# Three stack buffers and another instruction order in a fused token, attention and feed-forward kernel

## The chip, the cores and the metric

The kernel runs on one core of a Trainium2 chip. The core has five engines with a queue of instructions each: TensorE (PE), VectorE (DVE), ScalarE (ACT), GpSimd (POOL) and SyncE (SP), which here only issues DMAs. Each queue runs in order, and the engines meet only through semaphores. The metric is the device time of one execution in microseconds.

## The reference

The input `x` is 16 batches of 128 features by 250 positions, in float32. Three layers follow each other, each on rows of 256 numbers:

```
emb   = x^T w_emb^T + b_emb                       (250 x 256 per batch)
gates = softmax(relu(emb w1^T + b1) w2^T + b2)
h     = layernorm(emb + emb * gates) * gamma + beta
n     = layernorm(h)
c     = n W_dkv^T                                 (latent, 128 wide)
score = causal(q_lat c^T / 4),  16 heads of 16    (q_lat from n W_dq^T W_uq^T k_eff)
h     = h + concat_heads(softmax(score) c v_eff)
n2    = layernorm(h)
xq    = round(n2 / s1),  s1 = max|n2| / 127       (one scale over all of n2)
g     = gelu((xq w1q^T + b1) * s1 * sw1)
gq    = round(g / s2),   s2 = max|g| / 127        (one scale over all of g)
out   = h + (gq w2q^T + b2) * s2 * sw2
```

The two global maxima cut the work: no first-layer product can start before the last batch's `n2` is there, and no second-layer product before the last gelu.

## The kernel before

`attention` works through the 16 batches in a software pipeline. `schedule(step)` (L94) calls, 20 times, a `step(p0, p1, p2, p3, p4)` for each engine, where `p0` is the newest batch and `p4` that of four steps ago; a step lists by hand the order in which this engine handles its tasks of the five batches. An engine's step need not lie at the same time as another's with the same number. The order of tasks in these lists, the waits in front of each task, and the number of buffers set the order of all work.

A batch goes this way. PE makes the hidden layer (`hidden`, two pairs of column blocks), the gate's logits (`logit`, two halves) and the embedding rows (`embedding_rows`); VectorE and ScalarE make the gate, the product and the normalised `h` (`gate_max`, `gate`, `gated`, `gated_moments`, `centred`, `normalise`, `norm1_moments`, `norm1`). PE turns the rows (`norm_t`) and makes the latent, the queries and the keys (`latent`, `queries`, `keys`, `value_rows`).

Queries and keys are float32, but the products of the scores run in bf16. So each is cut into three bf16 parts whose sum is the number: ScalarE copies the product as the first part (`first_part`, L487), VectorE subtracts it (`split`, L721), ScalarE copies the rest as the second part (`second_part`), and GpSimd makes the third (`third_part`, L405). The parts lie in one buffer, `parts`. The DMA queue of SP copies them into the rows of `q_stack` and `k_stack`, six terms each (`stacked`, L328), so that one matmul of 96 rows gives the sum of the six products. These are twelve copies of 128 KB per batch. There are two of each stack, and batch n uses the one of its parity. Before the twelve copies of batch n the queue waits until every shifted score of batch n-2 has been computed:

```python
wait(sp, s_shift_mm, (n - 1) * HEADS)
```

`scores(b, g)` (L1006, four groups of four heads) waits for all twelve and fills the one score buffer `ps_s`; VectorE takes the masked maxima of each group (`maxima`, L729). PE turns the negated maxima (`maxima_t`), VectorE writes them into further rows of `q_stack` (`max_row`, `max_rows`), and `shifted` (L1029) computes each head's scores again with the maximum already subtracted, turned, into one of two banks of `ps_t`; ScalarE's `exponentials` make probabilities of them, and PE sums them up with the values (`attend`, `attended_rows`). `attention_rows`, `residual` and `residual_moments` on VectorE end the layer. Two PSUM banks, `bank_a[0]` and `bank_a[1]`, are shared by hidden layer, embedding, logits, normalised rows, latent, queries, keys and values; the waits at the head of these PE tasks keep them apart.

In the first steps ScalarE also rounds the feed-forward weights (`rounded_weights`, `integer_weights`, four instructions).

`feed_forward` (L1161) first makes the integers of the 8 blocks of 500 rows: block 0 on VectorE (`first_integers`), the others on GpSimd. PE turns a block (`transposed`), VectorE copies it out of PSUM (`turned`), and `first_layer` runs over 4 super blocks of two blocks and 8 column blocks; ScalarE makes the gelu, and VectorE reduces the range of two column blocks at a time (`ranges`). After the global scale, ScalarE and VectorE round the gelu to integers, VectorE casts them to bf16 (`first_pieces` for block 0, in four pieces; `second_integers` for the halves of the others), PE runs the second layer, GpSimd adds the bias to the 16 residuals, VectorE makes the 16 results (`results`), and SP writes each out with one DMA.

The functions that the change touches:

Of the kernel before, what the change touches and what calls it, by code (L numbers as in the profile page):

```python
# [43 lines left out]
HEADS = 16  # L44
# [15 lines left out]
MAX_ROWS = 2 * MAX_HEADS  # L60
EPS = 1e-5
# [12 lines left out]
class Batch:  # L74


    def __init__(self, n):
        self.n, self.parity = n, n % 2
# [50 lines left out]
def attention(nc, whole, sem, x, w_emb, w_emb_t, b_emb, b_emb_row, w1_t, b1, w2_t, b2, gamma, beta, w_dq, w_uq_t,  # L129
              w_dkv_t, w_uk, w_uv, w_o_t, f_w1_t, f_b1, f_w2_t, f_b2,  # L130
              h2, n2_rows, n2_absmax, ident, ident_bf, ones, f_w1q, f_w2q, f_b1_col, f_b2_row, w_range):
    with ExitStack() as ctx:
# [38 lines left out]
        y_norm = sb("y_norm", [TT, TILES, DIM])  # L171
# [5 lines left out]
        q_stack = [sb(f"q_stack{i}", [P, HEADS, COLS], BF16) for i in range(2)]  # L177
        k_stack = [sb(f"k_stack{i}", [P, HEADS, COLS], BF16) for i in range(2)]
# [3 lines left out]
        masked = sb("masked", [TT, GH, TILES, SEQ], BF16)  # L182
# [96 lines left out]
        s_stack = [sem(f"s_stack{i}") for i in range(2)]  # L279
# [19 lines left out]
        N_CONST, N_PICK, N_PAD, N_PARTS, N_HX = 15, 4, 3, 8, 3  # L299
# [5 lines left out]
        def _(sp):  # L305
# [22 lines left out]
            def stacked(b, side, part, there):  # L328

                wait(sp, there[side], b.n + 1)  # L330
                for t in range(TERMS):
                    if (Q_PART, K_PART)[side][t] == part:
                        stack = (q_stack, k_stack)[side][b.parity]
                        sp.dma_start(stack[t * HEAD_DIM:(t + 1) * HEAD_DIM, :, :],
                                     parts[:, side, part, :, :]).then_inc(s_stack[b.parity], 16)

            for n in range(BATCHES):
                b = Batch(n)

                wait(sp, s_shift_mm, (n - 1) * HEADS)  # L340
                stacked(b, 1, 0, s_part1)
                stacked(b, 1, 1, s_part2)
                stacked(b, 0, 0, s_part1)
                stacked(b, 0, 1, s_part2)
                stacked(b, 1, 2, s_part3)
                stacked(b, 0, 2, s_part3)

        @block.gpsimd
        def _(pool):
# [30 lines left out]
            for i in range(2):  # L380
# [29 lines left out]
            def step(p0, p1, p2, p3, p4):  # L410
                if p2:
                    third_part(p2, 1)
                    third_part(p2, 0)
                if p1:
                    inverse_root(p1, 1)
                if p0:
                    inverse_root(p0, 0)
                if p4:
                    inverse_root(p4, 2)

# [4 lines left out]
        def _(act):  # L425
# [105 lines left out]
            def step(p0, p1, p2, p3, p4):  # L531
                if p0:
                    hidden(p0, 0)
                if p4:
                    attended(p4, 1)
                if p0:
                    hidden(p0, 1)
                if p3:
                    exponentials(p3, 0, 2)
                if p2:  # L540
                    value_rows(p2)
                if p3:
                    exponentials(p3, 2, 2)
                if p1:
                    norm1(p1)
                if p3:
                    exponentials(p3, 4, 2)
                if p1:
                    norm_t(p1)
                if p3:  # L550
                    exponentials(p3, 6, 2)
                if p0:
# [3 lines left out]
                    if p0.n == 3:  # L556
                        rounded_weights(1)
                if p3:
                    exponentials(p3, 8, 2)
                if p1:  # L560
                    latent(p1)
# [4 lines left out]
                if p3:  # L566
                    exponentials(p3, 10, 2)
                if p1:
                    first_part(p1, 1)
                if p3:  # L570
                    attended(p3, 0)
                    exponentials(p3, 12, 2)
                if p1:
                    second_part(p1, 1)
                    first_part(p1, 0)
                if p3:
                    exponentials(p3, 14, 2)
                if p1:
                    second_part(p1, 0)
                if p4:  # L580
                    norm2(p4)
# [5 lines left out]
        def _(dve):  # L587
# [85 lines left out]
            def gated(b):  # L673
# [3 lines left out]
                wait(dve, s_y_norm, 2 * b.n)  # L677
# [16 lines left out]
            def centred(b):  # L694

                wait(dve, s_h1, 2 * b.n)
                for t in range(TILES):
                    dve.scalar_tensor_tensor(out=y_norm[:, t, :], in0=y_gated[:, t, :], scalar=mv[:, 0, t, 0:1],
# [818 lines left out]
```

## Time and profile before

| what | value |
|---|---|
| median of 3 runs | 694.44 us (692.05 to 696.11) |
| profiled execution | 694.56 us, span 692.8 us |
| busy: PE, weight loads, DVE, ACT, POOL | 514.7, 398.8, 462.2, 329.4, 127.7 us |
| attention, feed-forward | up to about 583 us, from there to the end |
| granted TensorE clock, mean | 0.861 |
| copies into the stacks | 192 of 128 KB |

The span is the time from the first to the last instruction, and the profiled execution lasts 1.8 us longer. Busy time is the sum over an engine's instructions; matmuls overlap each other, so a busy PE is not one at its peak. A row of the timeline gives the start, the duration, the engine, the line and what is written from what, and in brackets how long the engine had been idle and whose end released it.

### The profile page before, as it was taken

The numbers are of one execution on the slowest core, as the hardware profiler recorded it, in microseconds if no ns is written. First come the engines' busy times: TensorE is split into PE (matmuls) and PEld (weight loads), VectorE is DVE, ScalarE is ACT, GpSimd is POOL, SyncE is SP. The second block draws the span as 40 slices with busy tenths as digits, with TensorE's granted clock in tenths as the row PEclk, the third lists the DMA queues.
The fourth block names the chain that finished last, engine by engine and source line by source line (L and its number), as shares of the span: only waits on it lengthen the run. The fifth ranks groups of instructions, "written<-read, shape, count | busy, mean of one in ns | idle before, by whom it ended". The sixth has DMA issues, their size and how long they took to land. (4 is left out here: it accounts for less than half of the span.)

```text
span 692.8 us, 11983 instructions
## 1 busy us (share of the span) xinstructions
PE 514.7 (74%) x3854; PEld 398.8 (58%) x3854; DVE 462.2 (67%) x1789; ACT 329.4 (48%) x661; POOL 127.7 (18%) x169
## 2 busy tenths in 40 slices
PE   3865879696877969696969696877849483885782
PEld 2643657575666748575757575665737362331682
DVE  5163848395857667585859495857768384688991
ACT  0213437273636445463736363635437163586850
POOL 6002101020202011120202020202111011700950
PEclk8787889798989888898989798989888697798897
DMA  9307243443616070707153343617072500000132
GB/s 275 116 1 91 45 47 50 44 59 35 77 17 91 2 92 1 92 19 75 30 63 51 42 61 33 80 13 92 2 93 33 60 1 2 0 1 0 35 105 99
DMA packets 38640, 36.81 MB, mean 53 GB/s; under 512 B 3862, under 2 KB 38067, under 8 KB 38579
## 3 DMA queue, kind: packets, MB, share of 16 engines
q1 hardware_dynamic: 37602, 35.00, 35.1%
q10 hardware_dynamic: 976, 1.05, 0.5%
q8 instruction: 32, 0.52, 0.4%
q14 instruction: 30, 0.24, 0.2%
HBM read 6.77 MB, written 4.10 MB: 16 GB/s over the span
## 5 line engine op out<-in xcount | busy, mean ns | idle before, releaser
L472 ACT ACTIVATE probs<-ps_t 125x375 f32<-125x375 f32 x256 | 117.0, 488 | 190.7 <-PE ps_t L1046 188.3
L735 DVE CUSTOM_DVE_ANT_0 masked<-ps_s,causal 125x125 bf16<-125x125 f32 x256 | 58.8, 288 | 136.0 <-PE ps_s L1017 135.5
L1016 PE MATMUL ps_s<-k_stack,q_stack 96*125 96x125 bf16 x256 | 57.3, 253 | 102.0 <-DMA q_stack<-parts 102.0
L397 POOL TENSOR_TENSOR rstd<-var_eps,minus_half 125x2 f32<-125x2 f32 x48 | 32.8, 693 | 463.0 <-DVE var_eps L692 322.6
L1016 PEld LDWEIGHTS ps_s<-k_stack,q_stack 96*125 96x125 bf16 x256 | 39.9, 159 | 111.5 <-DMA q_stack<-parts 97.4
L739 DVE CUSTOM_DVE_ANT_0 masked<-ps_s,causal 125x250 bf16<-125x250 f32 x256 | 91.3, 413 | 0.0
L1042 PE MATMUL ps_t<-q_stack,k_stack 112*125 112x250 bf16 x256 | 76.9, 301 | 4.1 <-issue 2.3
L950 PE MATMUL bank_a<-w_sb,hid_t 128*125 128x256 f32 x256 | 79.9, 468 | 0.0
L1046 PE MATMUL ps_t<-diagonal,ident_bf 125*125 125x250 bf16 x256 | 74.8, 292 | 0.0
L950 PEld LDWEIGHTS bank_a<-w_sb,hid_t 128*125 128x125 f32 x256 | 58.6, 241 | 14.1 <-issue 3.8
L1017 PE MATMUL ps_s<-k_stack,q_stack 96*125 96x250 bf16 x256 | 59.2, 311 | 0.0
L1044 PE MATMUL ps_t<-q_stack,k_stack 112*125 112x125 bf16 x256 | 59.2, 231 | 0.0
L1062 PE MATMUL ps_y<-probs,values 125*32 125x250 f32 (+1 forms) x1024 | 55.1, 333 | 0.2
L1042 PEld LDWEIGHTS ps_t<-q_stack,k_stack 112*125 112x125 bf16 x256 | 38.2, 149 | 12.9 <-issue 8.2
L1296 ACT ACTIVATE gelu<-ps_h,bias,columns 128x1000 f32<-128x1000 f32 x32 | 35.5, 1191 | 16.1 <-PE ps_h L1439 15.9
L918 PE MATMUL bank_a<-x_sb,w_hx 128*128 128x250 f32 x128 | 35.5, 404 | 8.0 <-DVE w_hx L617 6.4
L1347 DVE TENSOR_REDUCE g_absmax<-gelu 128x1 f32<-128x2000 f32 (+1 forms) x17 | 35.3, 2108 | 9.2 <-ACT gelu L1296 8.9
L1017 PEld LDWEIGHTS ps_s<-k_stack,q_stack 96*125 96x125 bf16 x256 | 41.4, 162 | 0.1
L407 POOL TENSOR_TENSOR parts<-rest,parts 128x500 bf16<-128x500 f32 x32 | 36.0, 1125 | 27.9 <-ACT parts L496 27.9
L1062 PEld LDWEIGHTS ps_y<-probs,values 125*32 125x32 f32 x1024 | 27.2, 109 | 24.2 <-issue 10.5
L1044 PEld LDWEIGHTS ps_t<-q_stack,k_stack 112*125 112x125 bf16 x256 | 38.4, 150 | 4.0
L1439 PE MATMUL ps_h<-x_t,f_w1q 128*128 128x500 bf16 x128 | 33.7, 412 | 8.1 <-DVE x_t L1342 7.9
(159 smaller groups left out, 1027.9 us busy)
## 6 DMA issues: line engine op xcount, KB each, us to landing
k_stack<-parts SPq DMA_DIRECT2D x96, 128.0 KB, 4.8
q_stack<-parts SPq DMA_DIRECT2D x96, 128.0 KB, 6.7
out<-h SPq DMA_DIRECT2D x16, 250.0 KB
n_rows<-f_w_t SPq DMA_DIRECT2D x2, 1024.0 KB
x_sb<-x SPq DMA_DIRECT2D x2, 750.0 KB, 9.9
n_rows<-w_t ACTq DMA_DIRECT2D x1, 512.0 KB, 3.5
w_sb<-w_t SPq DMA_DIRECT2D x1, 512.0 KB
x_sb<-x SPq DMA_DIRECT2D x1, 375.0 KB, 8.8
```

Source lines behind the costliest of these rows:

```text
L407: pool.tensor_tensor(parts[:, side, 2, :, 0:SEQ], rest[:, side, :, :], parts[:, side, 1, :, 0:SEQ], ALU.subtract).then_inc(s_part3[side], 1)
L472: act.activation(probs[g % 2][:, :, j, :], ps_t[0:TT, h % 2, 0:3 * TT], ACT.Exp, scale=HEAD_DIM ** -0.5).then_inc(s_exp, 1)
L735: dve.tensor_tensor_reduce(masked[:, j, 0, 0:TT], ps_s[0:TT, 0, j * TT:(j + 1) * TT], causal[:, TT:SEQ], 1.0, LOWEST, ALU.add, ALU.max, sc ...
L739: dve.tensor_tensor_reduce(masked[:, j, 1, :], ps_s[0:TT, 1 + j // 2, j % 2 * SEQ:(j % 2 + 1) * SEQ], causal[:, :], 1.0, LOWEST, ALU.add, ...
L918: mm = pe.matmul(hid_bank[pair][:, k * SEQ:(k + 1) * SEQ], w_hx[:, h * P:(h + 1) * P], x_sb[:, b.n, :], start=True, stop=True)
L950: mm = pe.matmul(logit_bank[0:TT, t * DIM:(t + 1) * DIM], hid_t[:, c, t * TT:(t + 1) * TT], w2_sb[:, c, :], start=False, stop=(c == HC - 1 ...
L1016: pe.matmul(ps_s[0:TT, 0, j * TT:(j + 1) * TT], q[:, 0:TT], k[:, 0:TT], start=True, stop=True)
L1017: mm = pe.matmul(ps_s[0:TT, 1 + j // 2, j % 2 * SEQ:(j % 2 + 1) * SEQ], q[:, TT:SEQ], k[:, 0:SEQ], start=True, stop=True)
L1042: pe.matmul(ps_t[0:TT, h % 2, TT:3 * TT], k[:, 0:TT], q[:, 0:SEQ], start=True, stop=False, skip_group_check=True)
L1044: pe.matmul(ps_t[0:TT, h % 2, 0:TT], k[:, TT:SEQ], q[:, TT:SEQ], start=False, stop=False, skip_group_check=True)
L1046: pe.matmul(ps_t[0:TT, h % 2, 0:SEQ], ident_bf[0:TT, 0:TT], diagonal[:, :, :], start=False, stop=True, skip_group_check=True).then_inc(s_s ...
L1062: mm = pe.matmul(ps_y[SLOT * j:SLOT * (j + 1), col + t * TT:col + SEQ], values[b.parity][:, t, h, :], p, start=(t == 0), stop=(t == TILES ...
```

## The change

The stacks get a third buffer: batch n uses buffer n mod 3, the copies wait for the shifted scores of batch n-3, and the semaphore of a stack counts by threes. `y_norm` goes: the centred rows are written to `y_gated` in place, and `gated` waits for `s_h1` in place of `s_y_norm`. `masked` is stored without its unused part.

The task lists of PE, ScalarE, VectorE, GpSimd and SP get another order. On PE a step now begins with the queries; the latent moves from the end of one step to the next one; embedding rows come behind the latent and the keys behind the embedding; the two hidden pairs come later, with a group of scores and a head between them. On SP the queries' six copies come before the keys'. The banks are dealt out anew: queries and embedding rows in `bank_a[1]`, keys and latent in `bank_a[0]`, and the waits that protect the banks follow. `maxima_t` and `shifted` wait for other counts of `s_exp` and `s_max_row`.

In the feed-forward part VectorE makes the integers of blocks 0 and 1 (`FIRST = 2`), GpSimd those from block 2 on; the second block of the next super block is turned after column block 2 instead of 3 (PE) or 4 (VectorE); and GpSimd's additions wait until VectorE has made five casts (the four pieces of block 0 and the first half of block 1).

The diff, cut to its core (the new task lists of ScalarE, VectorE and PE are written one task behind the other, without their `if`s; the old lists stand in the functions above):

```diff
+STACKS = 3
...
-        self.n, self.parity = n, n % 2
+        self.n, self.parity, self.third = n, n % 2, n % STACKS
...
-        qk_bank = [bank_a[0], bank_a[1]]
+        qk_bank = [bank_a[1], bank_a[0]]
...
-        emb_bank = bank_a[0]
+        emb_bank = bank_a[1]
...
-        latent_bank = bank_a[1]
+        latent_bank = bank_a[0]
...
             def stacked(b, side, part, there):
+                wait(sp, s_shift_mm, (b.n - STACKS + 1) * HEADS)
                 wait(sp, there[side], b.n + 1)
...
-                wait(sp, s_shift_mm, (n - 1) * HEADS)
-                stacked(b, 1, 0, s_part1)
-                stacked(b, 1, 1, s_part2)
-                stacked(b, 0, 0, s_part1)
-                stacked(b, 0, 1, s_part2)
-                stacked(b, 1, 2, s_part3)
-                stacked(b, 0, 2, s_part3)
+                    stacked(p0, 0, 0, s_part1)
+                    stacked(p0, 0, 1, s_part2)
+                    stacked(p0, 0, 2, s_part3)
+                    stacked(p0, 1, 0, s_part1)
+                    stacked(p0, 1, 1, s_part2)
+                    stacked(p0, 1, 2, s_part3)
...
             # GpSimd, the step (before: third_part(p2, 1), third_part(p2, 0), roots of p1, p0, p4)
+                    inverse_root(p1, 0)
                     inverse_root(p1, 1)
                     inverse_root(p4, 2)
+                    third_part(p1, 0)
+                    third_part(p1, 1)
...
             # ScalarE, first_part and the new order of the step
-                wait(act, s_stack[1 - b.parity], 16 * STACK_DMAS * ((b.n + 1) // 2))
+                wait(act, s_stack[(b.n - 1) % STACKS], 16 * STACK_DMAS * ((b.n - 1) // STACKS + 1))
...
+  second_part(p2, 1), hidden(p0, 0), exponentials(p3, 0, 1), hidden(p0, 1), exponentials(p3, 1, 2), attended(p4, 1),
+  exponentials(p3, 3, 1), value_rows(p2), exponentials(p3, 4, 2), norm1(p1), exponentials(p3, 6, 2), norm_t(p1),
+  exponentials(p3, 8, 2), gate(p0), first_part(p1, 0), exponentials(p3, 10, 2), attended(p3, 0),
+  exponentials(p3, 12, 1), second_part(p1, 0), latent(p1), exponentials(p3, 13, 1), norm2(p4), first_part(p1, 1),
+  exponentials(p3, 14, 2)
...
             # VectorE, the new order of the step
+  attention_rows(p4, 0), maxima(p2, 0), gate_max(p0), residual(p4), maxima(p2, 1), residual_moments(p4),
+  minus_maxima(p2, 0), split(p1, 0), maxima(p2, 2), gated(p0), max_row(p2, 0), max_rows(p2, 0), split(p1, 1),
+  gated_moments(p0), maxima(p2, 3), centred(p0), minus_maxima(p2, 1), normalise(p0), norm2_range(p4),
+  norm1_moments(p0), attention_rows(p3, 1), max_row(p2, 1), max_rows(p2, 1)
...
             # PE: hidden, embedding_rows, latent, queries, value_rows
                 if pair == 0:
-                    wait(pe, s_rest[1], b.n - 1)
-                    wait(pe, s_hid[0], 2 * (b.n))
+                    wait(pe, s_y_gated, 2 * (b.n))
                 if pair == 1:
-                    wait(pe, s_rest[0], b.n - 1)
-                    wait(pe, s_y_gated, 2 * (b.n))
+                    wait(pe, s_rest[1], b.n - 1)
+                    wait(pe, s_gate_exp, 2 * (b.n))
...
-                wait(pe, s_gate_exp, 2 * (b.n + 1))
+                wait(pe, s_rest[0], b.n)
+                wait(pe, s_hid[0], 2 * (b.n + 1))
...
-                wait(pe, s_n1t, b.n + 1)
+                wait(pe, s_gate_exp, 2 * min(b.n + 2, BATCHES))
+                wait(pe, s_rest[1], b.n)
...
-                wait(pe, s_y_gated, 2 * min(b.n + 2, BATCHES))
-                wait(pe, s_rest[0], b.n)
+                wait(pe, s_n1t, b.n + 1)
...
-                wait(pe, s_rest[1], b.n + 1)
+                wait(pe, s_y_gated, 2 * min(b.n + 2, BATCHES))
+                wait(pe, s_rest[0], b.n + 1)
...
             # PE, the new order of the step
+  queries(p2), shifted(p4, 10, 2), attend(p4, 1), scores(p3, 2), shifted(p4, 12, 1), latent(p2), embedding_rows(p1),
+  shifted(p4, 13, 1), maxima_t(p3, 0), keys(p2), attend(p4, 2), shifted(p4, 14, 2), hidden(p0, 0), scores(p3, 3),
+  shifted(p3, 0, 1), hidden(p0, 1), shifted(p3, 1, 1), attend(p4, 3), shifted(p3, 2, 1), value_rows(p2),
+  shifted(p3, 3, 2), logit(p0, 0), attended_rows(p4, 1), shifted(p3, 5, 1), maxima_t(p3, 1), attended_rows(p4, 0),
+  scores(p2, 0), logit(p0, 1), shifted(p3, 6, 2), norm_t(p1), attend(p3, 0), shifted(p3, 8, 1), scores(p2, 1),
+  shifted(p3, 9, 1)
...
+FIRST = 2
...
-            for m in range(1, BLOCKS):
-                pool.wait_ge(f_first, 2) if m == 1 else pool.wait_ge(f_ints, m - 1)
+            for m in range(FIRST, BLOCKS):
+                pool.wait_ge(f_first, 2 * FIRST - 1) if m == FIRST else pool.wait_ge(f_ints, m - FIRST)
...
             pool.wait_ge(g_scale_s, 4)
+            pool.wait_ge(g_q, converted(1, 0))
...
-                    if s + 1 < SUPERS and h in (0, 4):
-                        turned(2 * (s + 1) + h // 4)
+                    if s + 1 < SUPERS and h in (0, 2):
+                        turned(2 * (s + 1) + h // 2)
...
-                    if s + 1 < SUPERS and h in (0, 3):
-                        transposed(2 * (s + 1) + h // 3)
+                    if s + 1 < SUPERS and h in (0, 2):
+                        transposed(2 * (s + 1) + h // 2)
```

## Rows read from the trace of the kernel before

**Rows 1.** The list of waits, whole span: total us, times, longest us.
```profile
PE ps_s L1016 <- DMA q_stack<-parts: 102.0, 16, 8.6
DVE masked L735 <- PE ps_s L1017: 135.5, 35, 10.0
```

**Rows 2.** PE's timeline, starts of `scores(b, 0)`: start us, us, [idle <-releaser].
```profile
68.42 0.34 PE L1016 MATMUL ps_s<-k_stack,q_stack 96*125 96x125 bf16 x1 [7.47 <-DMA q_stack<-parts]
...
94.93 0.36 PE L1016 MATMUL ps_s<-k_stack,q_stack 96*125 96x125 bf16 x1 [4.62 <-DMA q_stack<-parts]
...
292.20 0.37 PE L1016 MATMUL ps_s<-k_stack,q_stack 96*125 96x125 bf16 x1 [6.21 <-DMA q_stack<-parts]
...
324.17 0.37 PE L1016 MATMUL ps_s<-k_stack,q_stack 96*125 96x125 bf16 x1 [6.33 <-DMA q_stack<-parts]
...
486.69 0.36 PE L1016 MATMUL ps_s<-k_stack,q_stack 96*125 96x125 bf16 x1 [6.14 <-DMA q_stack<-parts]
...
517.71 0.37 PE L1016 MATMUL ps_s<-k_stack,q_stack 96*125 96x125 bf16 x1 [6.91 <-DMA q_stack<-parts]
...
547.10 0.36 PE L1016 MATMUL ps_s<-k_stack,q_stack 96*125 96x125 bf16 x1 [8.63 <-DMA q_stack<-parts]
```

**Rows 3.** PE's timeline inside one step: head 15, last rows, latent.
```profile
276.76 0.27 PE L1046 MATMUL ps_t<-diagonal,ident_bf 125*125 125x250 bf16 x1
...
285.39 0.60 PE L1075 MATMUL bank_a<-ident,y_t 128*125 128x128 f32 x4
...
299.84 1.01 PE L971 MATMUL bank_a<-n_t,w_dkv_sb 128*128 128x250 f32 x4
```

**Rows 4.** Timeline of the SP queue, first copies of that step.
```profile
277.06 3.32 SPq L334 DMA_DIRECT2D k_stack<-parts  x5
```

**Rows 5.** Windows: us, busy PE, PEld, DVE, ACT, POOL, PEclk, DMA share, GB/s.
```profile
265.15:297.01 31.86, 25.65 (x213) 20.64 (x211) 22.88 (x106) 16.05 (x38) 4.58 (x7) 0.89 0.42 51
...
278.00:284.00 6.00, 6.00 (x51) 4.71 (x52) 5.80 (x25) 4.99 (x13) 1.10 (x1) 1.00 0.99 129
284.00:290.00 6.00, 1.99 (x14) 1.30 (x12) 2.80 (x11) 1.46 (x3) 0.89 (x2) 0.89 1.13 126
290.00:297.01 7.01, 4.81 (x25) 4.40 (x26) 2.95 (x18) 0.97 (x2) 0.00 (x0) 0.61 0.08 9
```

**Rows 6.** Groups of instructions by line and form: busy us, mean ns, idle.
```profile
L983 PE MATMUL bank_a<-n_t,w_q 128*128 128x250 f32 x128 | 30.1, 378 | 0.0
...
L1401 DVE CAST n_rows<-n_rows 128x2000 bf16<-128x2000 int16 x14 | 14.4, 1026 | 0.1
...
L1390 DVE CAST n_rows<-n_rows 128x1000 bf16<-128x1000 int16 x4 | 5.5, 1426 | 0.1
...
L438 ACT ACTIVATE n_rows<-n_rows,round_col,w_inv 128x2048 f32<-128x2048 f32 x2 | 4.2, 2107 | 0.0
```

**Rows 7.** ScalarE's timeline, first part of the keys in that step.
```profile
272.76 0.59 ACT L491 ACTIVATE parts<-bank_a 128x500 bf16<-128x500 f32 x1 [0.30 <-PE bank_a L992]
```

**Rows 8.** VectorE's timeline, first maximum of group 1 of a step.
```profile
299.60 0.29 DVE L735 CUSTOM_DVE_ANT_0 masked<-ps_s,causal 125x125 bf16<-125x125 f32 x1 [1.18 <-PE ps_s L1017]
```

**Rows 9.** VectorE's timeline in the first layer: start us, us, [idle <-releaser].
```profile
590.23 0.68 DVE L1342 COPY x_t<-ps_n 128x1008 bf16<-128x1008 bf16 x1 [1.67 <-PE ps_n L1426]
594.80 2.24 DVE L1347 TENSOR_REDUCE g_absmax<-gelu 128x1 f32<-128x2000 f32 x1 [3.89 <-ACT gelu L1296]
...
607.27 2.24 DVE L1347 TENSOR_REDUCE g_absmax<-gelu 128x1 f32<-128x2000 f32 x1 [2.63 <-ACT gelu L1296]
...
618.64 2.23 DVE L1347 TENSOR_REDUCE g_absmax<-gelu 128x1 f32<-128x2000 f32 x1 [1.52 <-ACT gelu L1296]
...
629.79 8.75 DVE L1347 TENSOR_REDUCE g_absmax<-gelu 128x1 f32<-128x2000 f32 x5 [0.91 <-ACT gelu L1296]
```

**Rows 10.** Timeline of the SP queue, first output copies.
```profile
651.38 3.64 SPq L1263 DMA_DIRECT2D out<-h  x3
```

**Rows 11.** Windows after the last result, columns as in Rows 5.
```profile
680.00:684.00 4.00, 0.00 (x0) 0.00 (x0) 0.08 (x1) 0.00 (x0) 0.00 (x0) 1.00 0.34 117
```

More of the change, by code:

```diff
@@ L176, in attention @@
         rest = sb("rest", [P, 2, KC, SEQ])
-        q_stack = [sb(f"q_stack{i}", [P, HEADS, COLS], BF16) for i in range(2)]
-        k_stack = [sb(f"k_stack{i}", [P, HEADS, COLS], BF16) for i in range(2)]
+        q_stack = [sb(f"q_stack{i}", [P, HEADS, COLS], BF16) for i in range(STACKS)]
+        k_stack = [sb(f"k_stack{i}", [P, HEADS, COLS], BF16) for i in range(STACKS)]
         values = [sb(f"values{i}", [TT, TILES, HEADS, SLOT]) for i in range(2)]
@@ L278, in attention @@
         s_values = sem("s_values")
-        s_stack = [sem(f"s_stack{i}") for i in range(2)]
+        s_stack = [sem(f"s_stack{i}") for i in range(STACKS)]
         s_score_mm = sem("s_score_mm")
@@ L379, in _ @@
             pool.wait_ge(s_slots, 4)
-            for i in range(2):
+            for i in range(STACKS):
                 rows = k_stack[i][MAX_ROW:MAX_ROW + MAX_ROWS, :, :].rearrange("p (g j) n -> p g j n", j=MAX_HEADS)
@@ L538, in step @@
                 if p3:
-                    exponentials(p3, 0, 2)
+                    exponentials(p3, 1, 2)
+                if p4:
+                    attended(p4, 1)
+                if p3:
+                    exponentials(p3, 3, 1)
                 if p2:
@@ L542, in step @@
                 if p3:
-                    exponentials(p3, 2, 2)
+                    exponentials(p3, 4, 2)
                 if p1:
@@ L676, in gated @@
                 wait(dve, s_emb_tok, b.n + 1)
-                wait(dve, s_y_norm, 2 * b.n)
+                wait(dve, s_h1, 2 * b.n)
                 for t in range(TILES):
@@ L697, in centred @@
                 for t in range(TILES):
-                    dve.scalar_tensor_tensor(out=y_norm[:, t, :], in0=y_gated[:, t, :], scalar=mv[:, 0, t, 0:1],
+                    dve.scalar_tensor_tensor(out=y_gated[:, t, :], in0=y_gated[:, t, :], scalar=mv[:, 0, t, 0:1],
                                              in1=gamma_row[:, :], op0=ALU.subtract, op1=ALU.mult)\
@@ L820, in step @@
                     minus_maxima(p2, 0)
+                if p1:
+                    split(p1, 0)
+                if p2:
+                    maxima(p2, 2)
                 if p0:
@@ L1022, in maxima_t @@
                 wait(pe, s_neg_max, 2 * b.n + pair + 1)
-                wait(pe, s_exp, b.n * HEADS + (-1, 3)[pair])
+                wait(pe, s_exp, min(b.n * HEADS + (-3, 5)[pair], BATCHES * HEADS))
                 for t in range(TILES):
@@ L1081, in step @@
             def step(p0, p1, p2, p3, p4):
+                if p2:
+                    queries(p2)
+                if p4:
+                    shifted(p4, 10, 2)
+                    attend(p4, 1)
+                if p3:
+                    scores(p3, 2)
+                if p4:
+                    shifted(p4, 12, 1)
+                if p2:
+                    latent(p2)
+                    if is_first(p2):
+                        weight_maxima()
                 if p1:
@@ L1109, in step @@
                 if p3:
-                    scores(p3, 3)
-                    shifted(p3, 0, 2)
+                    shifted(p3, 2, 1)
                 if p2:
                     value_rows(p2)
+                if p3:
+                    shifted(p3, 3, 2)
+                if p0:
+                    logit(p0, 0)
                 if p4:
```

156 lines of the change are left out of this document (66 added, 90 removed).

## The prediction

> **What bounds the kernel now.** I read the list of waits first, then the two timelines of PE and of the DMA queue, then the windows. The longest wait of PE is that of `scores` (L1016) for the copies into the stacks: 102.0 us in 16 waits, one per batch; VectorE's 135.5 us before the maxima is mostly the same wait seen one engine on [rows 1]. The starts of `scores(b, 0)` give the step: 391.76 us from batch 1 to batch 13, so 12 steps of 32.65 us, and each start carries about 6.2 us of idle PE [rows 2].
>
> Why it waits is in one step: PE ends head 15 of batch n-2 at 277.0 [rows 3]; at 277.06 the DMA queue, which had stood at `wait(sp, s_shift_mm, (n - 1) * HEADS)` because both buffers were taken, issues the first of twelve copies [rows 4]; the scores start at 292.20 [rows 2]. The copies take 15.14 us and start only when a batch has left its buffer, so copies and PE's later work stand one behind the other. PE has been free since 286.0 [rows 3].
>
> The same step gives what is left without that wait. Of 31.97 us from 292.20 to 324.17, 6.33 are idle [rows 2]: 25.64 us of work. After the idle time the granted clock, which knows the levels 1.2 and 2.4 GHz, is 0.61 of the higher in the mean over 7 us that hold 4.81 us of PE work [rows 5]; all of it at full clock would be 2.93 us, so up to 1.9 us go too. I take 1.5: PE needs **24.1 us** a step. VectorE is busy 22.88 us, ScalarE 16.05, GpSimd 4.58 [rows 5].
>
> **Part by part.** *Three buffers.* The wait is now for batch n-3, whose last head runs some 15 us before the new parts exist: it holds nobody. Two more copies of the head picks on GpSimd lie in the start-up, where nobody asks GpSimd for anything; cost 0, at most 4 us if that cover were gone. But a free buffer alone is not enough: batches 0 and 1 found fresh buffers, and PE still waited 7.47 and 4.62 us [rows 2]. So the order has to move the copies too.
>
> *The order.* PE begins a step with the queries, then 10 to 15 of the heads, latent, embedding, keys; the queue takes the queries' six copies first, whose parts exist early, and the keys' six behind them. From the start of `scores(p2, 0)` to the end of the next queries PE has, in the old trace, 7.64 us up to the latent [rows 3], less the 1.5 of slow clock, less two of its six heads (0.5, estimate), plus the queries, 30.1 us by 16 batches = 1.9 [rows 6]: 7.5 us. ScalarE's copy that makes the first part follows with 0.30 + 0.59 us [rows 7], then come the 15.14 us: the loop over the transfers is **23.5 us**, just under PE's 24.1. By my reading of the new PE order the keys' first part comes some 6.5 us behind the queries', when six copies at 15.14 / 12 = 1.26 us are nearly through, so the queue does not run dry.
>
> So three loops end close together: PE 24.1, transfers 23.5, VectorE 22.9. Each engine's queue is in order, and the new waits have work behind them: `embedding_rows` now stands for `split(p2, 0)` on VectorE (it stood for the gate's exponentials), with heads 13 to 15 and the keys behind it on PE; `latent` for the last gate; `value_rows` for `y_gated`. By program order all are met about half a microsecond to several before PE gets there. VectorE's one wait of a step that is not the DMA's is 1.18 us [rows 8]; with nothing idle left to hide such a wait, I let about one a step through, 1.1 us: **25.2 us** a step. Bounds: 24.1 with no wait, 28.1 if VectorE takes such a wait before each of its four maxima (22.9 + 4.7, and 0.5 for the handover).
>
> *Sum for the attention.* Twelve steps: 391.8 - (12 x 25.2 + 3.8) = 85.6 us; the 3.8 is for the four weight activations of about 2.1 us on ScalarE [rows 6], which the old order hid in the idle time (0 to 8.4; I take a little under half). Batches 0 and 1 lose part of their 7.47 and 4.62 us, since the queries' copies no longer wait behind embedding and keys: 4.4 and 2.2, bounds 0 and the whole wait. Batches 14 and 15 come 31.0 and 29.4 us after the one before [rows 2]; the transfer loop allows 23.5 and, without the second logit half, 22.0: 14.9 us. The end after the last scores keeps its length (2 us either way). Together 107.1 us.
>
> *In place of `y_norm`, `masked` smaller, other banks:* same instructions, same sizes; nothing beyond the waits above. At worst the new wait of `gated` for `s_h1` costs the 0.5 us of one such instruction per step, which lies in the bound of 28.1.
>
> *First layer.* VectorE makes the integers of block 1 as well, where it stood 1.67 us until PE had turned them from GpSimd's [rows 9]: 1.2 us (0 to 1.7). `turned` of each second block comes one range reduction earlier, before two reductions of 2.24 us instead of one; VectorE's waits for the gelu at the three changes of the super block, 2.63 + 1.52 + 0.91 = 5.1 us [rows 9], come from first-layer products that stand for exactly this copy. I count all (0 to 5.1): the reductions then run back to back, and VectorE is the end of this stretch.
>
> *Second layer.* GpSimd's additions start only after five casts. Beside them a cast of 1000 columns takes 1.43 us, one of 2000 columns 1.03 in the mean [rows 6], so at most 0.5 would do: four casts give 3.6 us, and the first addition, now later, takes back 0.2; 3.4 (bounds 1.9, if the first result has to wait out a whole addition of some 1.7 us, to 4.9). The first output copy starts at 651.38 [rows 10]. Once started, the outputs flow at 0.34 of the DMA engines and 117 GB/s even in 680 to 684, when no engine computes [rows 11]; the end is set by the copies, so an earlier first result is an earlier end, and the additions' later lock on the casts is covered by the copies. Layer total: 1.2 + 5.1 + 3.4 = 9.7 us.
>
> **The sum** is made against the profiled execution, 694.56 us (its span is 692.8; the runs' median is 694.44): 694.56 - 107.1 - 9.7 = **578 us**.
>
> One reading of the Trainium skill weighs against PE as the floor. The trace shows PE busy 25.65 and its weight loads 20.64 us of a step of 31.86 [rows 5]. "Perfetto Trace Analysis", Identifying the Most-Contended Engine, says that matmul busy time is no good measure of headroom because matmuls are pipelined, and that weight-load time is. By that page of the Trainium skill PE has some 3.5 us a step in hand.
>
> **The rivals.** *A: the engines catch on each other.* VectorE, not PE, sets the step: 28.1 us, 2.9 us more in 11.5 steps, 611 us. For it: 22.88 of 24.1 us busy and one buffer of scores between PE and VectorE. Against: several other VectorE tasks lie between the maxima.
>
> *B: the copies are still late.* As in batch 1, 4.62 us a step, with the slow clock behind it: 24.1 + 4.6 + 1.5 = 30.2 us, 5.0 us more in 12 steps, 638 us. For it: only 0.6 us separate the two loops. Against: PE has its slack between queries and scores lengthened.
>
> *C: PE is not full.* Matmul rows overlap; then VectorE's 22.9 + 0.5 = 23.4 us rules, 1.8 less in 12 steps: 556 us. Against: between 293 and 286 of the next step PE's instructions follow each other without a wait. The page of the Trainium skill named above would give this case.
>
> *D: no effect on the step.* `parts` is still single, so a batch's copies must have landed before the next first part; if that wait took the place of the old one, the step stays and only the layers gain: 685 us. Against: it asks for a landing that lies 8 us back.
>
> *E: slower.* The copies now run the whole time beside busy engines. If that made them slower, the transfer loop 7.5 + 0.9 + copies would rule; the point from which it loses is 24 us for twelve, 1.6 times as long. At twice the time the loop is 38.7 us: 12 x 6.0 = 72 us more, 39 more in the four outer batches, 9.7 less: some 795 us. Against it: 129 GB/s from 278 to 284 with PE busy all the time, 126 GB/s from 284 to 290 with PE nearly idle [rows 5].
>
> **From the cases to the numbers.** Forecast 0.58 (578 us; its own range 562 to 595, steps of 24.1 to 26.6), A 0.20, B 0.09, C 0.06, D 0.04, E 0.03. The range 556 to 615 holds the forecast, A and C, and leaves out B, D, E and some edges. Faster by over 0.5% (about what a measurement of this kernel can tell from no change): 0.96; the rest is E, 0.03, and 0.01 for a D with nothing gained in the layers.
>
> **What will show it.** Right: PE's wait for the stack copies falls from 102.0 us to under 25; `scores(b, 0)` starts 24 to 26.5 us apart; the granted clock stays near 1.0 over the steps; gaps of VectorE at the super-block changes are gone; the first output copy comes 9 to 10 us sooner after the start of the layers, and 41 us before the end. Wrong: PE idle at `scores` for 3 us or more a step (B), VectorE idle before maxima for over 4 us a step (A), copies of over 20 us per batch (E).

## The result, and the profile after

The changed kernel takes 564.87 us (median of 4 runs, 563.15 to 566.67), the kernel before in the same comparison 693.63 us (692.05 to 696.11): a ratio of 0.814, 95% interval 0.810 to 0.818. Repeated later it took 563.62 us (561.73 to 564.85) against 690.28, 0.816 (0.813 to 0.819). Ratios leave out slow runs, those over 1.5% above the fastest of the same kernel; there is one, of the last kernel below. The profiled execution took 563.15 us; its span is 561.2, 131.6 less than before.

What [rows 1] show is nearly gone. In the list of waits after (total us, times, longest) PE waits for the copies in four batches only:

```profile
DVE masked L740 <- PE ps_s L1024: 29.3, 32, 3.9
PE ps_s L1023 <- DMA k_stack<-parts: 11.8, 4, 3.4
```

PE's timeline, the starts of `scores(b, 0)` that answer to [rows 2] (batches 0, 1, 2, 3, 9, 13, 14, 15):

```profile
68.35 0.24 PE L1023 MATMUL ps_s<-k_stack,q_stack 96*125 96x125 bf16 x1 [3.26 <-DMA k_stack<-parts]
...
90.81 0.36 PE L1023 MATMUL ps_s<-k_stack,q_stack 96*125 96x125 bf16 x1 [3.06 <-DMA k_stack<-parts]
...
117.60 0.22 PE L1023 MATMUL ps_s<-k_stack,q_stack 96*125 96x125 bf16 x1
...
141.76 0.22 PE L1023 MATMUL ps_s<-k_stack,q_stack 96*125 96x125 bf16 x1
...
286.72 0.22 PE L1023 MATMUL ps_s<-k_stack,q_stack 96*125 96x125 bf16 x1
...
383.36 0.22 PE L1023 MATMUL ps_s<-k_stack,q_stack 96*125 96x125 bf16 x1
...
406.58 0.27 PE L1023 MATMUL ps_s<-k_stack,q_stack 96*125 96x125 bf16 x1 [2.06 <-DMA k_stack<-parts]
...
430.00 0.37 PE L1023 MATMUL ps_s<-k_stack,q_stack 96*125 96x125 bf16 x1 [3.44 <-DMA k_stack<-parts]
```

From batch 2 to batch 13 every step is 24.16 us, without a wait in front. Windows of one such step and of the stretch behind batch 1's wait (columns as in [rows 5]):

```profile
262.56:286.72 24.16, 24.16 (x212) 19.24 (x211) 21.67 (x106) 15.92 (x39) 4.61 (x7) 1.00 0.39 67
90.81:97.00 6.19, 6.19 (x45) 5.08 (x46) 3.08 (x17) 1.42 (x4) 0.00 (x0) 0.73 0.00 1
```

The DMA queue in that step, which answers to [rows 4]: the queries' six copies start 8.05 us after the scores, the keys' 6.3 us later, and the last lands about 2 us before the next scores.

```profile
270.61 5.30 SPq L336 DMA_DIRECT2D q_stack<-parts  x6
276.95 5.47 SPq L336 DMA_DIRECT2D k_stack<-parts  x6
```

VectorE in the layers, which answers to [rows 9] and to the casts of [rows 6]: one wait of 3.70 us before the first range, then none up to 513.64. Two casts of 1000 columns take 0.75 us together (`x2` is two instructions in one row), 0.42 each. The last two rows are the waits in the second layer:

```profile
471.28 0.68 DVE L1352 COPY x_t<-ps_n 128x1008 bf16<-128x1008 bf16 x1 [0.37 <-PE ps_n L1436]
475.67 2.24 DVE L1357 TENSOR_REDUCE g_absmax<-gelu 128x1 f32<-128x2000 f32 x1 [3.70 <-ACT gelu L1305]
...
481.14 6.51 DVE L1357 TENSOR_REDUCE g_absmax<-gelu 128x1 f32<-128x2000 f32 x3
...
500.64 13.00 DVE L1357 TENSOR_REDUCE g_absmax<-gelu 128x1 f32<-128x2000 f32 x7
...
516.88 0.75 DVE L1400 CAST n_rows<-n_rows 128x1000 bf16<-128x1000 int16 x2
...
519.82 0.68 DVE L1411 CAST n_rows<-n_rows 128x2000 bf16<-128x2000 int16 x1 [0.75 <-ACT n_rows L1318]
522.39 0.75 DVE L1418 SCALAR_TENSOR_TENSOR h<-ps_h,columns,h 125x512 f32<-125x512 f32 x1 [1.90 <-PE ps_h L1475]
```

Stage by stage, from the two profiled executions:

| stage | predicted gain, us | measured |
|---|---|---|
| start to batch 0's scores | 4.4 | 0.1 |
| batch 0 to 1 | 2.2 | 4.1 |
| batch 1 to 13 (391.76 to 292.55) | 85.6 | 99.2 |
| batch 13 to 15 (60.41 to 46.64) | 14.9 | 13.8 |
| last scores to the layers | 0 | 0.6 |
| layers' start to the reduction over all ranges (55.37 to 48.14) | 6.3 | 7.2 |
| to the first output copy (12.81 to 9.49) | 3.4 | 3.3 |
| first output copy to the end (41.42 to 38.03) | 0 | 3.4 |

### The profile page after: what moved, and what is told of

Read it like the earlier page. It is cut to its first block and busy times, and to the rows that moved or that the text cites. A ratio compares the mean times of both kernels' runs of the same rounds, so it can differ in the third digit from the quotient of the medians.

```text
span 561.2 us, 12082 instructions
## 1 busy us (share of the span) xinstructions
PE 481.4 (86%) x3854; PEld 371.6 (66%) x3854; DVE 447.0 (80%) x1791; ACT 325.6 (58%) x661; POOL 130.4 (23%) x169
## 5 line engine op out<-in xcount | busy, mean ns | idle before, releaser
L1049 PE MATMUL ps_t<-q_stack,k_stack 112*125 112x250 bf16 x256 | 72.9, 285 | 4.0 <-ACT probs L474 1.7
L1053 PE MATMUL ps_t<-diagonal,ident_bf 125*125 125x250 bf16 x256 | 70.3, 275 | 0.0
L956 PE MATMUL bank_a<-w_sb,hid_t 128*125 128x256 f32 x256 | 64.6, 398 | 0.0
L1023 PE MATMUL ps_s<-k_stack,q_stack 96*125 96x125 bf16 x256 | 48.6, 228 | 13.0 <-DMA k_stack<-parts 11.8
L1051 PE MATMUL ps_t<-q_stack,k_stack 112*125 112x125 bf16 x256 | 56.3, 220 | 0.0
L956 PEld LDWEIGHTS bank_a<-w_sb,hid_t 128*125 128x125 f32 x256 | 47.7, 196 | 10.2 <-issue 3.8
L1024 PE MATMUL ps_s<-k_stack,q_stack 96*125 96x250 bf16 x256 | 50.9, 280 | 0.0
L1023 PEld LDWEIGHTS ps_s<-k_stack,q_stack 96*125 96x125 bf16 x256 | 36.1, 143 | 17.8 <-DMA k_stack<-parts 9.1
L1049 PEld LDWEIGHTS ps_t<-q_stack,k_stack 112*125 112x125 bf16 x256 | 35.2, 138 | 16.9 <-issue 12.9
L1051 PEld LDWEIGHTS ps_t<-q_stack,k_stack 112*125 112x125 bf16 x256 | 35.5, 139 | 5.4
L1024 PEld LDWEIGHTS ps_s<-k_stack,q_stack 96*125 96x125 bf16 x256 | 36.2, 142 | 1.0
L1475 PE MATMUL ps_h<-f_w2q,n_rows 128*125 128x256 bf16 x256 | 30.4, 282 | 6.2 <-DVE n_rows L1411 3.7
```

Of the source, the lines that this page charges most:

```text
L956: mm = pe.matmul(logit_bank[0:TT, t * DIM:(t + 1) * DIM], hid_t[:, c, t * TT:(t + 1) * TT], w2_sb[:, c, :], start=False, stop=(c == HC - 1 ...
L1023: pe.matmul(ps_s[0:TT, 0, j * TT:(j + 1) * TT], q[:, 0:TT], k[:, 0:TT], start=True, stop=True)
L1024: mm = pe.matmul(ps_s[0:TT, 1 + j // 2, j % 2 * SEQ:(j % 2 + 1) * SEQ], q[:, TT:SEQ], k[:, 0:SEQ], start=True, stop=True)
L1049: pe.matmul(ps_t[0:TT, h % 2, TT:3 * TT], k[:, 0:TT], q[:, 0:SEQ], start=True, stop=False, skip_group_check=True)
L1051: pe.matmul(ps_t[0:TT, h % 2, 0:TT], k[:, TT:SEQ], q[:, TT:SEQ], start=False, stop=False, skip_group_check=True)
L1053: pe.matmul(ps_t[0:TT, h % 2, 0:SEQ], ident_bf[0:TT, 0:TT], diagonal[:, :, :], start=False, stop=True, skip_group_check=True).then_inc(s_s ...
```

## The experiments

The theory: batch n's twelve copies stay off PE's path only if they find a free buffer, if the parts exist early, and if the queue takes the early parts first; then PE's own work of 24.1 us is the step. The rivals: one of these does it alone, or VectorE or the transfers set the step. The kernel before, run beside them on the same chips, took 689.79 to 693.06 us; where no number of runs is given there was one execution.

**The new order with two buffers.**

```diff
-STACKS = 3
+STACKS = 2
```

> The changed kernel with two buffers of stacks in place of three. Theory (the copies leave the path only if they have both a free buffer and early parts): in the changed kernel the last head of batch n-2 ends at 277.5 in a step whose scores(b,0) starts at 286.72, and the twelve copies would start only there: 277.5 + 15.1 = 292.7, so a wait of about 6 us at scores, a step of 30.3 to 31.5 us, about 650 us in all. Rival (the new order alone does it, the third buffer is not needed): steps of 24.2 to 25 us, 565 to 575 us.

Measured: 684.99 us, steps of 32.7. The theory held, but its size was wrong: I had left the step some of the gain (30.3 to 31.5 us), and it has none. PE's timeline: head 15, and the next scores:

```profile
337.48 0.27 PE L1053 MATMUL ps_t<-diagonal,ident_bf 125*125 125x250 bf16 x1
...
352.88 0.37 PE L1023 MATMUL ps_s<-k_stack,q_stack 96*125 96x125 bf16 x1 [5.79 <-DMA k_stack<-parts]
```

With two buffers the step is a loop of two pieces: from the scores (320.11) to head 15's end (337.75) 17.6 us, then the copies, 15.1. The old order had 16.7 + 15.3 (292.20 to head 15's end at 308.87, and to 324.17). I had put the first piece at 14.9, its length at full clock; behind the wait the granted clock is 0.82 in the mean from 320.11 to 335.00.

**The third buffer alone.** The wait for head 15 of batch n-3 and the third stack, put into the kernel before (with `y_norm` in place and `masked` smaller, to make room); its core:

```diff
-                wait(sp, s_shift_mm, (n - 1) * HEADS)
+                wait(sp, s_shift_mm, (n - STACKS + 1) * HEADS)
```

> The kernel before with the third buffer (y_norm in place and masked smaller, to make room), in the old order of all engines and with the old layers behind. Theory: the keys' first part exists 19.4 us before the scores in the old trace, so the copies may start some 4 us earlier than after head 15 of batch n-2 at 277.0; PE's wait at scores falls from 6.2 to between 2 and 4.6 us a step (4.6 is what batch 1 waited with a fresh buffer), part of the slow clock behind it goes, the step is 28 to 30.5 us, in all 635 to 670 us. Rival 1 (the buffer alone does it): steps of 24 to 25 us, about 580 us. Rival 2 (the buffer was not the limit): 32.6 us, about 695 us.

Measured: 640.91 us, twelve steps of 28.5 on average, as the theory said. The DMA queue and PE's scores:

```profile
283.16 3.15 SPq L334 DMA_DIRECT2D k_stack<-parts  x5
```

```profile
298.34 0.37 PE L1016 MATMUL ps_s<-k_stack,q_stack 96*125 96x125 bf16 x1 [2.62 <-DMA q_stack<-parts]
```

The copies now wait for the keys' parts: 13.2 us from the scores at 269.99, and 15.2 more for the copies.

**The old order of the DMA queue alone.**

```diff
-                    stacked(p0, 0, 0, s_part1)
-                    stacked(p0, 0, 1, s_part2)
-                    stacked(p0, 0, 2, s_part3)
                     stacked(p0, 1, 0, s_part1)
                     stacked(p0, 1, 1, s_part2)
+                    stacked(p0, 0, 0, s_part1)
+                    stacked(p0, 0, 1, s_part2)
                     stacked(p0, 1, 2, s_part3)
+                    stacked(p0, 0, 2, s_part3)
```

> The changed kernel with the DMA queue's copies in the old order (keys' first and second parts, then the queries', then both third parts); nothing else is changed. Theory (the order of the queue is part of the gain: the queries' parts exist 6 us before the keys' and may not stand behind them): the first copy starts when the keys' first part is made, 14.3 us after the scores of the batch before, and the twelve take 15.1 us: 29.5 us, with the slow clock after the wait up to 31.5; in all 630 to 655 us. Rival (with three buffers the order of the queue does not matter, the two sides only trade places): 24.2 to 25.5 us, 565 to 580 us.

Measured: 681.87 us, steps of 31.9. The queue and PE's scores:

```profile
376.01 3.13 SPq L336 DMA_DIRECT2D k_stack<-parts  x5
```

```profile
391.40 0.36 PE L1023 MATMUL ps_s<-k_stack,q_stack 96*125 96x125 bf16 x1 [5.45 <-DMA q_stack<-parts]
```

The rival falls, and the loss is larger than expected (655 us at most). Six transfers that stand behind six later ones undo nearly the whole change, with three buffers and all engines in the new order. With the keys first, the new order of the engines is even slower than the old one: 31.9 us a step, against 28.5 with the third buffer alone. The old order of the engines with the queries first was not run, so what the earlier parts give by themselves is not shown. The first copy starts 16.2 us after the scores (359.80): the 14.3 I counted, and the slow clock behind the wait. The window of this step (columns as in [rows 5]):

```profile
359.80:391.40 31.60, 26.15 (x210) 20.70 (x210) 21.85 (x105) 15.91 (x38) 4.61 (x7) 0.93 0.44 51
```

**PE lighter.** The logits leave out two of the four hidden column blocks.

```diff
-                for c in range(HC):
+                for c in range(HC // 2):
```

> The changed kernel with the logits made from two of the four hidden column blocks (eight of sixteen PE instructions a batch left out, 1.9 us of PE at full clock; ScalarE and VectorE work as before). Theory (the step of 24.16 us is PE's work and nothing else): the step falls to the next loop, which the prediction put at 23.5 us (transfers) and 22.9 (VectorE): 22.3 us if neither holds it, up to 23.5; in all 548 to 556 us. Rival 1 (VectorE or the transfers set the step already): 24.16 us, 565 us. In the trace of the changed kernel the last copy of a batch has landed some 2 us before its scores start, which speaks for 22.3.

Measured: 549.52 us, steps of 22.76. A window of one (columns as in [rows 5]):

```profile
277.16:299.90 22.74, 22.64 (x204) 17.75 (x203) 21.43 (x106) 16.04 (x38) 4.60 (x8) 1.00 0.49 71
```

Rival 1 falls: with less work on PE alone the step got shorter by 1.4 us, and from batch 4 to 13 no scores wait for the copies. PE is still busy 22.64 of 22.74; where the other 0.4 of the 1.9 us went is open.

**VectorE heavier.** Two more reductions per batch behind that of `norm2_range`:

```diff
+                for i in range(2):
+                    dve.tensor_reduce(more_max[:, i, b.n:b.n + 1], n2_rows[0:TT, 2 * b.n:2 * b.n + TILES, :],
+                                      AX.XY, ALU.max, apply_absolute_value=True)
```

> The changed kernel with two more range reductions of n2 per batch on VectorE (0.69 us each, 1.4 us a step; 21.7 becomes 23.0 us of a step of 24.16). Theory (PE is the floor and VectorE's waits are cover): the step stays at 24.16 to 24.4 us, 565 to 568 us. Rival (VectorE and PE catch on each other through the one score buffer): the step grows by about the added 1.4 us to 25.5, some 583 us.

Measured: 571.86 us, above the expected 568, but the step is what was asked: 24.16 from batch 4 to 13, with VectorE busy 22.76 in place of 21.67. The rest lies in the first steps, the last two batches, the way to the layers and the output copies (40.6 us).

```profile
264.76:288.92 24.16, 24.16 (x213) 19.24 (x211) 22.76 (x108) 16.04 (x38) 4.61 (x8) 1.00 0.43 67
```

**Fourteen copies for twelve.**

```diff
+                if part == 2:
+                    sp.dma_start(stack[MAX_ROW + MAX_ROWS:P, :, :],
+                                 parts[:, side, part, :, :]).then_inc(s_stack[b.third], 16)
```

> The changed kernel with fourteen stack copies per batch in place of twelve (one more behind the queries' six and one behind the keys' six, 128 KB each, into rows of the stacks that nobody reads; the scores wait for them too). By the prediction's term the transfer loop is 23.5 us, with two more copies of 1.26 us 26.0: the step becomes 26.0 us, 590 us in all. Rival (the loop has more room than the term says: the twelve copies take 14.0 us from the first issue to the last landing in a step of the changed kernel and land 2 us before the scores): 24.16 to 24.7 us, 565 to 573 us.

Measured: 595.72 us, steps of 25.45 on average from batch 2 to 13, each with a wait for the copies. The rival falls. In one step:

```profile
281.36 0.27 PE L1026 MATMUL ps_s<-k_stack,q_stack 96*125 96x125 bf16 x1 [0.81 <-DMA k_stack<-parts]
...
306.71 0.27 PE L1026 MATMUL ps_s<-k_stack,q_stack 96*125 96x125 bf16 x1 [0.98 <-DMA k_stack<-parts]
```

The first copy starts at 289.45, 8.1 us after the scores, and fourteen take 17.3 us, 1.23 each. For twelve that makes a loop of 22.9 us, where the prediction had 23.5; not all of the 2 us that I read as room in the step of the changed kernel is room: here the share of the DMA engines falls to 0.30 at 305.0, and the scores start only 1.7 us later.

**The old layers behind the new attention.** All edits of the feed-forward part are taken back; their core:

```diff
-FIRST = 2
...
-            pool.wait_ge(g_q, converted(1, 0))
...
-                    if s + 1 < SUPERS and h in (0, 2):
-                        turned(2 * (s + 1) + h // 2)
+                    if s + 1 < SUPERS and h in (0, 4):
+                        turned(2 * (s + 1) + h // 4)
```

> The changed kernel's attention with the feed-forward part of the kernel before. Theory (the layers' 13.9 us belong to the three edits in them): the feed-forward part is 109 to 110 us long as in the kernel before, in all about 579 us; first layer 55.4 us to the end of the ranges, first output copy 12.8 us behind that, 41 us from there to the end. Rival (the 3.4 us that the output copies themselves are shorter, 38.0 in place of 41.4 us at the same number of bytes, do not come from the edits but differ from run to run or with the attention's state): 106 us, about 575.5 us, with the copies running at 120 GB/s.

Measured: 576.82 us; 54.7 us to the last range, 12.80 to the first output copy, 40.2 from there. The first two stages are those of the kernel before, within 0.7 us, and belong to the edits. The third is neither 41.4 nor 38.0, which left it open whether the output copies belong to them.

**GpSimd's additions free.**

```diff
-            pool.wait_ge(g_q, converted(1, 0))
```

> The changed kernel without the wait of GpSimd's additions for five casts. Theory (the additions beside the casts are what the wait removes): VectorE's casts of 1000 columns take about 1.4 us each again in place of 0.75, the first output copy comes 12.8 us behind the end of the ranges in place of 9.5, the end 3.3 us later, some 568 us. Rival (the first result waits for PE anyway, 1.90 us in the changed kernel, so part of the slower casts is hidden): 10.5 to 11.5 us, 1 to 2 us later.

Measured: 566.53 us; the first output copy comes 12.81 us behind the ranges, as before, and VectorE's timeline shows why:

```profile
514.79 2.77 DVE L1399 CAST n_rows<-n_rows 128x1000 bf16<-128x1000 int16 x2
517.49 1.75 DVE L1394 TENSOR_SCALAR n_rows<-gelu,columns 128x1000 int16<-128x1000 f32 x1
...
521.97 1.74 DVE L1410 CAST n_rows<-n_rows 128x2000 bf16<-128x2000 int16 x1
```

So this one wait is the whole 3.3 us of the second layer. A row of two casts takes 2.77 us here and 0.75 with the wait: 1.4 us a cast and 0.42 (the 0.75 of the expectation is two casts). But the rounding between them (1.75 and 0.73 us) and the first cast of 2000 columns (1.74 and 0.68) are slower too.

**The changed kernel again.**

> The changed kernel again, unaltered, for a comparison on the same chip and for the length of the output copies (38.0 us in its first profile; 38.2 to 42.6 in the profiles since). Theory (this length differs from execution to execution by some 4 us whatever the kernel): 562 to 568 us, with the copies anywhere between 38 and 43 us. Rival (the changed kernel alone has the short copies): 38 us again.

Measured: 563.62 us (6 runs), and 38.0 us of output copies again. But the same layers had 38.2 and 38.3 us with two of the kernels above, 42.1 and 42.6 with the two below. So 38.0 is not the layers' own length, and the changed kernel is not alone with it. That the length differs between executions of one kernel is not shown, since this one had 38.0 both times; what sets it is open. In the windows from the first output copy to the end of the changed kernel and of the last kernel below, the bytes flow at 108 and at 98 GB/s:

```profile
523.17:561.20 38.03, 24.72 (x221) 23.93 (x220) 26.52 (x30) 17.11 (x10) 24.43 (x14) 0.92 0.32 108
```

```profile
512.20:554.30 42.10, 24.71 (x221) 23.93 (x220) 26.59 (x30) 17.10 (x10) 24.46 (x14) 0.88 0.30 98
```

**The head picks later.** The start-up had gained nothing. VectorE's timeline of the changed kernel:

```profile
9.09 2.22 DVE L605 TENSOR_TENSOR h<-h 3x512 f32<-3x512 f32 x1
11.34 1.97 DVE L602 CAST h<-h 3x512 bf16<-3x512 f32 x1
13.34 2.21 DVE L605 TENSOR_TENSOR h<-h 3x512 f32<-3x512 f32 x1
15.59 1.97 DVE L602 CAST h<-h 3x512 bf16<-3x512 f32 x1
...
19.41 0.74 DVE L622 COPY w_hx<-ps_s 128x256 f32<-128x256 f32 x2
```

GpSimd's six picks run from 5.01 to 17.27, 2.04 us each, and PE stands for w_hx, the weights of its first products in `hidden`. In the kernel before, with four picks, w_hx was copied at 16.34.

```diff
             pool.wait_ge(s_slots, 4)
+            pool.wait_ge(s_hx, N_HX)
```

> The changed kernel with one wait more: GpSimd's six head-pick copies start only when VectorE has made w_hx and b_h. Theory (the picks on GpSimd slow VectorE's small bias operations from 0.3 to 0.7 us each to about 2 us): the six operations of the bias split take some 3.5 to 4.5 us from 7.16 in place of 10.4, the copy to w_hx starts at 11 to 12 us in place of 19.41, everything behind it comes 7 to 8 us earlier, in all about 557 us. Rival 1 (VectorE's operations are slow there by themselves): w_hx at 19.4, 564.9 us. Rival 2 (the 7 to 8 us are lost again behind the picks, which now run beside VectorE's gate operations, or in the wait for the input and the weights): 560 to 565 us.

Measured: 560.03 us (4 runs, 557.02 to 562.00), 0.810 of before (0.807 to 0.813). The same operations:

```profile
7.51 0.68 DVE L606 TENSOR_TENSOR h<-h 3x512 f32<-3x512 f32 x1
8.22 0.41 DVE L603 CAST h<-h 3x512 bf16<-3x512 f32 x1
8.67 0.68 DVE L606 TENSOR_TENSOR h<-h 3x512 f32<-3x512 f32 x1
9.38 0.42 DVE L603 CAST h<-h 3x512 bf16<-3x512 f32 x1
...
11.65 0.73 DVE L623 COPY w_hx<-ps_s 128x256 f32<-128x256 f32 x2
```

Right in the mechanism: 7.8 us earlier. But the first scores come 6.9 us earlier (61.49; 68.35 in the changed kernel, 66.0 to 68.4 in five profiles with its start-up) and batch 2's only 3.8, so the time is 3 us above the 557 expected, at the edge of rival 2. What gave it back, compared with that one profile, is the clock behind the waits of batches 0 and 1, 0.80 and 0.51 here:

```profile
61.49:69.00 7.51, 7.08 (x36) 5.85 (x36) 5.18 (x33) 2.98 (x6) 0.00 (x0) 0.80 0.00 0
85.56:92.00 6.44, 6.44 (x26) 5.51 (x26) 3.08 (x17) 0.91 (x2) 0.00 (x0) 0.51 0.00 1
```

The changed kernel had 1.00 from 68.35 to 76.00 and 0.73 after batch 1.

**A better start-up.** On top of that, the weights' maxima go behind the gate of batch 1:

```diff
             # VectorE: weight_maximum(0), weight_maximum(1), weight_spread()
-            # behind merged_weights() in the first step
+            # behind gated_moments(p0) of batch 1; weight_scales() behind its norm1_moments
             # PE
-                        weight_maxima()   # behind latent(p2) of batch 0
+                    if is_first(p2):
+                        weight_maxima()   # in front of scores(p2, 0)
```

> The changed kernel with the later head picks of the run before and one more edit in the start-up: VectorE's two reductions of the feed-forward weights (2.24 us each), which stood ahead of the gate maximum of batch 1, now come behind gated_moments of batch 1, and PE's weight_maxima stands in front of the first scores in place of behind the first latent. Theory: PE's wait of 4.56 us before the first latent, which is for the gate of batch 1 behind those reductions, falls to under 1 us, and the 8 us at half clock behind it become shorter; the first scores start at 54 to 57 us in place of 61.5, in all 3 to 6 us less than with the picks alone: 551 to 557 us. Rival (the copies of batch 1 and the clock after their wait give it back, as they gave back 3 of the 7 us of the picks): 557 to 561 us.

Measured: 552.87 us (6 runs, 548.03 to 558.18), 0.798 of before (0.794 to 0.802), so 10.75 us less than the changed kernel beside it and the best version here. In the changed kernel PE stands 4.56 us before the first latent, and the keys' copies of batch 0 begin 7.4 us after the queries':

```profile
51.78 2.01 PE L978 MATMUL bank_a<-n_t,w_dkv_sb 128*128 128x250 f32 x4 [4.56 <-ACT gate_exp L464]
```

```profile
52.14 3.90 SPq L336 DMA_DIRECT2D q_stack<-parts  x6
59.56 3.81 SPq L336 DMA_DIRECT2D k_stack<-parts  x6
```

Here the first latent no longer waits, the keys' copies begin 3.95 us after the queries' (39.57 and 43.52), and the scores start at 55.05:

```profile
38.76 1.03 PE L980 MATMUL bank_a<-n_t,w_dkv_sb 128*128 128x250 f32 x4
...
55.05 0.34 PE L1025 MATMUL ps_s<-k_stack,q_stack 96*125 96x125 bf16 x1 [3.69 <-DMA k_stack<-parts]
```

The steps between stay at 24.16 us.

## Why the prediction was right, and where it was not

The sum gave 578 us, 13 more than the 564.87 measured.

**The step.** Right in the mechanism: the copies wait neither for a buffer nor behind the keys, and PE's 24.1 us at full clock, read out of a step that had 25.64, came true as 24.16. The 1.5 us taken for the slow clock, a choice below a bound of 1.9, was 1.48. The 1.1 us of "I let about one a step through" were wrong: from batch 2 to 13 nothing is let through, and two more VectorE tasks of 1.1 us do not change that. Twelve times 1.04 is 12.5 of the 13.6 us by which these steps beat the sum. The 3.8 us for the weight activations were not needed either: one of the four lies before the twelve steps, and the step with the last of them, from 117.60 to 141.76, is 24.16 us like the others. Against these 16.3 us stand 2.6 that the first step is longer, with the two other activations in it: 1.9 of them are slow clock behind batch 1's wait, the rest is idle time of PE.

**The two other loops.** The transfer loop, 23.5 by the sum, is 22.9 by the fourteen copies: 8.1 us to the first copy for 8.4, and 1.23 a copy for 1.26. So it does end just under PE. That the queue "does not run dry" was not quite right: the queries' copies have been issued at 275.9, the keys' first is issued at 276.95, and from 277.5 to 278.0 the share of the DMA engines is 0.09. VectorE's loop is not reached at 22.76 us of work.

**The rivals.** A (28.1 us) and C (23.4) are excluded by the steps of 24.16, B and D by the missing wait, E by the 1.23 us a copy. For C: 24.16 us of a step are PE's busy time, 19.24 its weight loads. By "Perfetto Trace Analysis", Identifying the Most-Contended Engine, in the Trainium skill the second is a measure of headroom and the first is not; here the time followed the first, and fell when PE's instructions were taken out.

**The start-up.** This is what failed: 4.4 us were counted up to batch 0's scores, and 0.1 came. Two steps were wrong. The first is "nobody asks GpSimd for anything; cost 0". Nobody waited for GpSimd, but VectorE ran beside it: five of its operations (three in the kernel before) took about 2 us, one pick each, instead of 0.4 to 0.7. The two added picks held w_hx back by 3.1 us, within the bound of 4 given. The Trainium skill's page "SBUF — State Buffer", Who interferes with whom, says that an instruction of VectorE and one of GpSimd on their shared port exclude each other for a whole instruction; this agrees with operations of one pick's length. The prediction used just this effect for the casts of the second layer and did not count it here.

But the picks are not all of it. The run with two buffers has four picks and w_hx at 16.32, and its first scores start at 66.33: 2.1 us before the kernel before, and no earlier than the earliest with six picks (66.0 and 66.3). The second wrong step is that the new waits "are met about half a microsecond to several before PE gets there". For the first latent, which now stands for the gate of batch 1, this does not hold: the gate is behind VectorE's reductions of the weights, and PE stood 4.56 us. Without that wait, and with the picks later in both, the first scores came another 6.4 us earlier (61.49 to 55.05). How the missing 4.3 us divide between the two steps is open.

**The layers.** 7.2 us for 6.3: right. The second layer's 3.3 for 3.4 is GpSimd's wait alone, but that the size fits is partly luck. Four casts gain 4.0 us, not 3.6 (1.43 to 0.42 each), and the rounding and the first long cast 2.1 more, which the sum left out. Against these 6.1 us stand two waits that it left out too: 0.75 us for ScalarE and 1.90 us for PE, at a granted clock of 0.50 from 517.44 to 520.00.

That the last 3.4 us in the table belong to the change is not shown: the output copies took 38.0 to 42.6 us with the new layers and 40.0 to 41.4 with the old ones. The profiled gain of 131.6 us is 2.8 over that of the medians, 128.8.

## What to carry to other kernels

When a wait for transfers is on the path, write the loop down as a sum: from the waiting work to what releases the first transfer, and then the transfers. A buffer, an earlier producer and the order of the DMA queue each replace only the first piece, and the largest of what is left decides: here the engines' new order with two buffers gave nothing in the step, the buffer alone 4.2 us, and all three 8.5. An operation that "costs nothing because nobody waits for it" has to be checked for who runs beside it.

## What the runs showed of the hardware

- A wait costs twice: with the old queue order PE was idle for 5.5 us a step, and its work grew from 24.16 to 26.15 us, at a mean granted clock of 0.93.
- Fourteen copies from one place of SBUF to another, 128 KB each, took 1.23 us each with PE busy 24.37 of 25.35 us, and twelve took 1.26 us each in the kernel before, where PE stood still for the last 6 us of them.
- Sixteen output copies of 250 KB took 38.0 to 42.6 us in thirteen profiles of different kernels; the changed kernel had 38.0 us twice.
- Beside GpSimd's additions VectorE's cast of 1000 columns took 1.43 us, without them 0.42; five small operations beside GpSimd's picks (2.04 us each) took 1.90 to 2.22 us, without them 0.41 to 0.68.
